# One exponential over two neighbouring tiles in a graph-attention kernel

### What does this kernel compute?

```python
def _L0_gnn_ref(X, local_pattern, long_range_pattern, W, V, ...):      # N = 2048 here, F = 256, H = 4, D = 64
    Xh = X.reshape(n, H, D).transpose(1, 0, 2)
    Xw = jnp.einsum('hnd,hde->hne', Xh, W)
    f1 = jnp.einsum('hnd,hd->hn', Xw, V[:, 0, :, 0])
    f2 = jnp.einsum('hnd,hd->hn', Xw, V[:, 1, :, 0])
    sig = jax.nn.sigmoid(f1[:, :, None] + f2[:, None, :])
    local_att = _masked_softmax(local_pattern[None] * sig, lmask)
    long_att = _masked_softmax(long_range_pattern[None] * sig, gmask)
    att = ALPHA * long_att + (1.0 - ALPHA) * local_att
    Xa = jnp.einsum('hij,hjd->hid', att, Xw)
    Xn = _batchnorm(Xa.transpose(1, 0, 2).reshape(n, F), enc_bn_gamma, enc_bn_beta)
    emb = _mlp_block(Xn, ...)
    Y = jnp.einsum('hij,hjd->hid', att, emb.reshape(n, H, D).transpose(1, 0, 2))
    Y = jnp.einsum('hnd,hed->hne', Y, W)
    out = _mlp_block(jax.nn.elu(Y.transpose(1, 0, 2).reshape(n, F)), ...)
    return out
...
x = _layernorm(x + _L0_gnn_ref(x, adj, adj, ...))     # local and long-range pattern are the same adj
x = _layernorm(x + _L1_gnn_ref(x, adj, L1_gnn_W))     # graph convolution with self loops
x = _layernorm(x + _L2_gnn_ref(x, adj, adj, ...))     # attention biased by 2*adj
x = _layernorm(x + _L3_gnn_ref(x, adj, L3_gnn_W, L3_gnn_b))
return x
```

### Which lines change?

The two exponential instructions of a pair, each over one 128 x 2048 tile, become one over 128 x 4096. It waits for the tanh of both tiles and raises `exp_done` by 2 when it ends. Between encoder and decoder the exponential of tile 3 stood behind `late_emb()` and that of tile 2 ahead of it; now both stand behind it. Everything else is the same.

```diff
--- before.py
+++ after.py
@@ -377,14 +377,10 @@
                         act.activation(att_tile(t), f1[:, h:h + 1, :], ACT.Tanh, scale=0.5,
                                        bias=f2_half[:, bass.ds(2 * m + k // 2, 1), h]).then_inc(tanh_done, 1)
 
-                def expo(m, t):
-                    act.wait_ge(tanh_done, 4 * m + (g0 + t + 1))
-                    act.activation(att_tile(t), att_tile(t), ACT.Exp, scale=0.5).then_inc(exp_done, 1)
-
                 def two_tiles(m, k):
                     tanhs(m, k)
-                    expo(m, k)
-                    expo(m, k + 1)
+                    act.wait_ge(tanh_done, 4 * m + (g0 + k + 2))
+                    act.activation(att[:, k:k + 2, :], att[:, k:k + 2, :], ACT.Exp, scale=0.5).then_inc(exp_done, 2)
 
                 start = 0
                 if g0 == 0:
@@ -403,10 +399,11 @@
                 act.activation(even_tile(u), f1[:, 2 * pair:2 * pair + 1, :], ACT.Tanh, scale=0.5,
                                bias=f2_half[:, j, 2 * pair:2 * pair + 1]).then_inc(tanh_done, 1)
 
-            def even_exp(u):
-
-                act.wait_ge(tanh_done, PASS + u + 1)
-                act.activation(even_tile(u), even_tile(u), ACT.Exp, scale=0.5).then_inc(exp_done, 1)
+            def even_exps(u):
+
+                act.wait_ge(tanh_done, PASS + u + 2)
+                tiles = early if u % 4 == 0 else att[:, 0:2, :]
+                act.activation(tiles, tiles, ACT.Exp, scale=0.5).then_inc(exp_done, 2)
 
             attention(0)
             act.wait_ge(full["f1"], H * NC)
@@ -460,21 +457,18 @@
 
             even_tanh(0)
             even_tanh(1)
-            even_exp(0)
-            even_exp(1)
+            even_exps(0)
             encode()
             even_tanh(2)
             even_tanh(3)
             keep_degrees(2, 5)
-            even_exp(2)
             late_emb()
-            even_exp(3)
+            even_exps(2)
             keep_rinv(1)
             for u in range(4, STEPS, 2):
                 even_tanh(u)
                 even_tanh(u + 1)
-                even_exp(u)
-                even_exp(u + 1)
+                even_exps(u)
             elu_parts("yw", None)
             elu_parts("dec", BIAS_DEC)
```

### What does the profiler show before the change?

One profiled execution on the slowest core, in us unless ns is written; L12 is line 12 of the kernel. 1 busy time (PEld: TensorE's weight loads), 2 busy tenths in 40 slices (PEclk: granted clock), 3 DMA queues, 4 the chain that ended last, 5 costly groups with the idle time before them and its releaser, 6 DMA issues.

```text
span 990.2 us, 14281 instructions
## 1 busy us (share of the span) xinstructions
PE 964.4 (97%) x5462; PEld 642.4 (65%) x5462; DVE 527.0 (53%) x841; ACT 487.5 (49%) x388; POOL 80.3 (8%) x125
## 2 busy tenths in 40 slices
PE   8999999999999999998999999999999999999996
PEld 5899999999955333235355556767676767674553
DVE  3888877656696866688522253323534326252224
ACT  5799999999957899953600010212121212110000
POOL 1111221111000400001100000000000000000000
PEclk9999999999999999999999999999999999999998
DMA  4577773343404787720000000000000000000001
GB/s 191 205 295 289 272 276 149 127 169 127 178 35 182 262 308 272 250 86 1 0 1 0 0 1 1 1 1 0 0 0 0 0 0 0 0 1 1 21 21 42
DMA packets 17789, 93.22 MB, mean 94 GB/s; under 512 B 1888, under 2 KB 7008, under 8 KB 7136
## 3 DMA queue, kind: packets, MB, share of 16 engines
q1 hardware_dynamic: 16784, 90.58, 24.4%
q10 hardware_dynamic: 976, 2.24, 0.7%
HBM read 57.16 MB, written 35.65 MB: 94 GB/s over the span
## 4 chain that ended last, share of the span: by engine, by line
PE 67%; issue 16%; ACT 10%; DVE 5%; DMA 1%; POOL 0%; SPq 0%; DVEq 0%; POOLq 0%
PE ps L1007 23%; PE ps L1208 10%; PE ps L1238 8%; PE ps L1118 8%; PE ps L1041 3%; PE ps L1176 3%; ACT big L403 2%; ACT x_now L409 2%; PE ps L1230 2%; ACT x_now L403 2%; ACT big L409 2%; PE ps L1135 1%; PE ps L1188 1%; PE ps L960 1%; PE ps L1211 1%
## 5 line engine op out<-in xcount | busy, mean ns | idle before, releaser
L1007 PEld LDWEIGHTS ps<-mov_s,big 128*128 128x128 f32 x2048 | 231.0, 192 | 5.6 <-DVE big L575 3.1
L1007 PE MATMUL ps<-mov_s,big 128*128 128x96 f32 x2048 | 234.0, 276 | 0.2 <-DVE big L575 0.2
L575 DVE TENSOR_TENSOR big<-big,adj_t 128x1024 f32<-128x1024 f32 x128 | 149.5, 1227 | 58.8 <-ACT big L382 58.1
L1118 PE MATMUL ps<-adj_t,big 128*128 (+1 forms) x640 | 142.5, 382 | 4.9 <-ACT big L495 4.3
L377 ACT ACTIVATE big<-f_all,f_half 128x2048 f32<-128x2048 f32 x64 | 124.7, 1991 | 7.2 <-PE ps L1007 6.6
L1208 PE MATMUL ps<-node_b,q_blk 128*128 128x512 f32 x256 | 123.0, 603 | 0.0
L382 ACT ACTIVATE big<-big 128x2048 f32<-128x2048 f32 x64 | 118.3, 1896 | 0.0
L1118 PEld LDWEIGHTS ps<-adj_t,big 128*128 128x128 bf16 x640 | 62.7, 98 | 81.9 <-issue 5.5
L1238 PE MATMUL ps<-node_a,f_all 128*128 128x256 f32 x512 | 113.8, 380 | 0.0
L1238 PEld LDWEIGHTS ps<-node_a,f_all 128*128 128x128 f32 x512 | 95.8, 190 | 13.2 <-DVE f_all L847 1.0
L518 ACT ACTIVATE f_all<-ps 128x512 f32<-128x512 f32 x32 | 19.1, 598 | 156.8 <-PE ps L1230 156.8
(11 more groups left out here) (139 smaller groups left out, 1021.8 us busy)
## 6 DMA issues: line engine op xcount, KB each, us to landing
odd_heads<-big SPq DMA_DIRECT2D x32, 1024.0 KB, 3.9
node_a<-in_adjT SPq DMA_DIRECT2D x16, 1024.0 KB, 5.9
f_all<-odd_heads SPq DMA_DIRECT2D x16, 1024.0 KB, 4.8
big<-odd_heads SPq DMA_DIRECT2D x16, 1024.0 KB, 4.8
x_now<-in_xT SPq DMA_DIRECT2D x2, 1024.0 KB, 6.4
x_now<-in_x SPq DMA_DIRECT2D x1, 2048.0 KB, 8.7
out<-x_now SPq DMA_DIRECT2D x4, 512.0 KB, 2.9
w_all<-in_weights ACTq DMA_DIRECT2D x1, 1792.0 KB, 8.0
```

The lines of the kernel that those rows point to most:

```text
L575: v.tensor_tensor(tile[:, :, o:o + N // 2], tile[:, :, o:o + N // 2], row[:, :, o:o + N // 2], ALU.mult).then_inc(mask_done, 1)
L1007: mm = pe.matmul(ps[:, HEAD_BANKS * (k % 2) + b // PER_BANK, o:o + MOVING], att_tile(k)[:, :, b * P:(b + 1) * P], mov_s[:, k, :], start=Fa ...
L1118: return pe.matmul(ps[:, c, :], parts[layer][s][:, j, c * P:(c + 1) * P], adj_t[:, j, bass.ds(m * CH, CH)], start=s == 0 and j == 0, stop= ...
```

### What were the times without the change?

| | us |
|---|---|
| median of 3 runs | 993.46 (992.55 to 994.05) |
| profiled execution, time | 992.04 |
| profiled execution, span | 990.2 |
| TensorE matmul busy | 964.4 (97%) |
| VectorE busy | 527.0 (53%) |
| ScalarE busy | 487.5 (49%) |
| ScalarE, tanhs of the passes (L377) | 64 x 1991 ns |
| ScalarE, exponentials of the passes (L382) | 64 x 1896 ns |
| TensorE, attention products (L1007) | 2048 x, 234.0 busy |

### What happened to the run time?

New time over old: 1.019, so slower.

The changed kernel took 1012.48 us (1012.13 to 1013.01 in four runs) against 993.75 for the kernel before: 1.019 times the time, 95% interval 1.0177 to 1.0202, or 18.7 us slower. The forecast was 997.3 us.

The account below looks back on a forecast made before the run. ScalarE was taken to set the pace in the later part of each pass and in the decoder steps. The sum was 993.5 + 3 (passes) + 1 (decoder) = 997.5 us; predicted 997.3 us, range 993.6 to 1001.

Parts of the forecast that it names:

- the boundary between the two attention passes: Between the passes VectorE's head drain sits between the two masks and delays an odd spill, up to 2 us once.
- the price of a pair: Where ScalarE sets the pace, each pair loses one instruction's fixed cost: an estimated 0.1 us saved, 7.39 to 7.30.
- That ScalarE sets the pace and that the tiles come later: Later part of each pass and decoder steps: ScalarE, never idle, sets the pace; a pair's first tile is released 1.7 us later.
- The ring limit: Passes: four tile buffers, mask, spill, tanh and exponential take 14.8 us for two pairs, eating most of the saving.
- The stretch at 7.18 us a pair: Passes: the slack with which TensorE ran at 7.18 us a pair until 105 us is expected to be lost.
- The late start of 1.7 us: Start of the passes: the first tile comes 1.7 us later in a chain of single tiles, so +1.7 us.
- The tails: End of the decoder steps: the last pair starts TensorE 1.7 us late; with eleven pairs saving 1.0 us, about +1.

### Why the change cost 19 us, and which steps of the prediction failed

The change fused the two exponentials of a pair of tiles into one instruction, and the kernel took 1012.5 us instead of 993.75, 18.7 us more where 3.8 were forecast. The step that failed most was the boundary between the two attention passes, sized at up to 2 us and about 9 in fact: the prediction did not have the weight load there, behind which a late spill (the write of a masked tile of an odd head to device memory) was issued. The second was the price of a pair, forecast as 0.1 us less and measured as 0.11 us more.

The main cause: the joint exponential hands the first tile of each pair over 1.8 us later. With ScalarE left exactly as it was and only VectorE's mask of the first tile held back until both exponentials were done, the kernel took 1006.9 us, 13.8 of the 18.7 us. The second cause: the joint exponential must wait for the tanh issued just ahead of it. With two exponentials, but the first waiting for the second tanh, the kernel took 998.6 us, 5.5 us more. Both side effects without any fusing gave 1014.0 us, 19.9 more than the kernel before beside it, where 13.8 and 5.5 add up to 19.3; what fusing saves is lost in the noise beside the 18.7 with it.

- **That ScalarE sets the pace and that the tiles come later was right.** The kernel before has ScalarE busy without a break at 7.39 us a pair while TensorE can do 7.18, and the forecast of a slower kernel rested on this. The direction came out, the size did not: +3.8 us were forecast and +18.7 measured.

- **The price of a pair had the wrong sign.** The prediction took 0.1 us off each pair, 7.39 to 7.30. The trace shows 7.50. The sum behind the 0.1 us does not come out as written: 0.60 us for 512 elements and 3.70 for two times 2048 give 0.81 ns an element and a fixed 0.18 us, not 0.85 and 0.1. But the size was not what failed. The fixed cost that fusing removes is real: from the joint exponential to the next tanh it is 3.52 us where two took 3.60. What was left out is the wait. In the old order, tanh 1, tanh 2, exp 1, exp 2, each exponential needs a result that is one instruction old, and it starts before its predecessor's recorded end: two tanhs recorded as 194.01 to 197.89 us are followed by an exponential at 197.79. The joint one needs the result of the instruction just ahead: two tanhs recorded as 191.61 to 195.49 us are followed by an exponential at 195.59, 3.98 us after the first tanh instead of 3.79. The account is 3.98 + 3.52 against 3.79 + 3.60. The durations were in the rows of the kernel before; that the wait was now for the immediate predecessor was in the diff and was not priced. The Trainium skill, Perfetto Trace Analysis, Optimizing Scalar/DVE Operations, puts the overhead of a ScalarE instruction on SBUF at about 93 ns and says that larger operations can improve throughput if the engine is saturated; the 0.08 us saved between the exponentials and the next tanh is near the figure, but on this saturated engine the wait took back 0.19 us and the pair became slower. ScalarE: Activation LUTs of the Trainium skill, What ACT_TABLE_LOAD costs, gives 186 ns + 0.833 ns an element for an activation with immediate operands and an overlap of about 93 ns between neighbours; worked out as an estimate, 4096 elements are 3.60 us, the trace has 3.62.

- **The boundary of the passes was sized at up to 2 us and cost about 9.** The prediction saw VectorE's head drain, the scaled copies of a finished head out of the accumulator, between the last two masks of the pass. With the weight load out of the way that wait is there, and it is 1.48 us. It missed what else is in flight: ScalarE issues a load of 1.8 MB of weights in the middle of the boundary. Before, the spill of the last odd tile but one was issued at 137.94 us and the weights at 139.41. The late release turned this round, weights 142.57 and spill 142.83. The same spill landed after 9.7 us instead of 4.3 and held its buffer 9.85 us, ScalarE stood 5.19 us and TensorE 4.9, and the tile after that ran at a granted clock of 0.50, the 1.2 GHz level, in 6.77 instead of 3.7 us. With the load moved behind the passes the changed kernel took 1004.7 us, 7 to 8 less, while the same move did nothing to the kernel before (993.9 us). The Trainium skill, DMA: Bandwidth & Descriptors, Issuing engines are not separate DMA queues, says that DMAs of all issuing engines interleave on the same 16 DMA engines; by that rule a transfer of SyncE meets one of ScalarE, and the trace agrees with a landing after 9.7 us beside 4.3 for the same spill of the kernel before.

- **The ring limit was right in kind.** With four tile buffers in a ring, a buffer comes free only when its spill has landed. The prediction worked out 14.8 us for a round of mask, spill, tanh and exponential, which is two pairs. The changed kernel's rounds in the first pass were 15.1 us, 0.1 more than the 15.00 that ScalarE alone needs at its new pace, and with ScalarE's timing untouched 14.95. In the second pass, without adjacency loads, the ring did not limit: ScalarE's own 2 x 7.50 us did, and 2 x 7.39 us in the kernel with only the late release. The stretch at 7.18 us a pair, in which TensorE had lived on the lead of the others, is gone as forecast. All of this together cost 2.0 us by the end of the first pass; how much of it is the ring and how much the slower pair was not tried.

- **The late start of 1.7 us did not come.** The first product started at 28.53 instead of 27.20 us, and that by the input load of that execution alone, 8.73 instead of 7.41 us, as the next tiles were also 1.3 us later and no more. VectorE is busy with copies and the first cast until the first mask, so an earlier or later exponential is not seen there (the first mask of the kernel before starts at 25.75 us, its first exponential at 20.45).

- **The tails were right and were one term short.** The pass and the decoder steps each end 1.7 to 1.8 us later, because TensorE's last two tiles cannot start before the joint exponential. The prediction counted this tail for the decoder only. With the joint exponential in the decoder alone the kernel took 997.4 us, +3.3, where +1 was forecast: 1.8 of tail, 0.4 of start and 1.3 of lost pace instead of 1.0 saved. In the changed kernel 1.7 us more came from the dense product behind, which ran partly at the lower clock (mean 0.72 from 455 to 461 us). With the weight load moved the changed kernel showed it too (5.38 us for the same eight records). The profiled executions with only the late release, with both side effects unfused and with the joint exponential in the decoder only did not (3.69 us), although TensorE's idle time just ahead of the product was 2.1 us in each of them. Why the clock falls there in some kernels and not in others stays open.

How the 13.8 us of late release split within themselves was read from the traces (boundary and low clock about 8, tails 4, pace of the first pass 1) and not tried: no kernel had late release alone with the weights moved. What the low clock behind the wait costs by itself was not tried either.

### What carries over to other kernels?

Before two instructions are fused, write down for each result when it is handed over and how old the newest input is: in the order tanh, tanh, exp, exp each input was one instruction old, and the first exponential started 3.78 us after the first tanh; waiting for the newest tanh made that 3.91, and the joint exponential 3.98, more than the 0.08 us that it saved. Fusing in the middle of a chain of engines delays the first half by a whole instruction, and every mask, spill and free buffer behind it comes later with it. Then look at the large transfers that are issued at fixed places: here a delay of under 2 us put a small, urgent spill behind one and cost 7 to 8 us.

### What did the runs show of the hardware that was not expected?

- An exponential that waits for the tanh just ahead of it starts 3.91 us after the first of two tanhs if it covers 2048 elements and 3.98 us if it covers 4096 as two tiles; with a wait for an older result it starts after 3.78 us.
- A spill of 1 MB lands 3.9 us after its issue as a median of the second pass. Issued 1.47 us ahead of a load of 1.8 MB from another queue it landed after 4.3 us; issued 0.26 us behind it, after 9.7 us, and 0.33 us behind it, in the kernel with only the late release, after 10.0 us.
- After 4.9 us of waiting TensorE's granted clock was 0.50 for over 5 us of work (159.8 to 165.0 us), although it had been at 1.00 before (150 to 154 us).
